# A Mamba block and a mixture of experts on one core: silus and four decays ahead of delta's pre-activation, the input's norm later, the convolution's low part last

## The edit

In rounds with a scan, ScalarE makes `xn1` in slot 10 and `xa` in slot 11, where slots 7 and 9 had them. In slot 3 the two silus of the first expert, and behind them the decays of states 12 to 15 (slots 4 and 5 before), stand ahead of Abs and Relu on delta's pre-activation; the last two rounds with a scan keep their decays in slots 4 and 5. The convolution takes its 24 products term by term: eight taps with both high parts, eight with the low part of the weights, eight with the low part of the input, and waits for the latter only ahead of the 17th.

```diff
+        CONV_TERMS = ((0, 0), (1, 0), (0, 1))
...
-                    for k, (w, a) in enumerate(((0, 0), (1, 0), (0, 1))):
-                        if part == 0 and k == 2:
+                    for k in range(3 * part, 3 * part + 3):
+                        (w, a), tap = CONV_TERMS[k // KC], k % KC
+                        if k == 2 * KC:
                             pe.wait_ge(xnlo_done, b + 1)
-                        last = nc.tensor.matmul(wide(pg, b), convw[w][:, part, :], xnT[a][:, part:part + length(b)],
-                                                start=(part == 0 and k == 0), stop=(part == KC - 1 and k == 2))
+                        last = nc.tensor.matmul(wide(pg, b), convw[w][:, tap, :], xnT[a][:, tap:tap + length(b)],
+                                                start=(k == 0), stop=(k == 3 * KC - 1))
...
-                return {4: (12, 13), 5: (14, 15), 14: (19, 20, 21, 22, 23), 15: (24, 25, 26, 27)}
+                return {3: (12, 13, 14, 15), 14: (19, 20, 21, 22, 23), 15: (24, 25, 26, 27)}
...
+            def decays_and_silu(i, st, n):
+                if n != 3:
+                    for m in decays_before(i).get(n, ()):
+                        b, m = state_at(st, m)
+                        if b is not None:
+                            decay(b, m)
+                for b, e in experts_at(SILU_AT, n, st):
+                    for f in range(FE):
+                        act.wait_ge(ehid_mm, b * NE * FE + e * FE + f + 1)
+                        if b * NE + e >= 2:
+                            act.wait_ge(eout_mm, b * NE + e - 1)
+                        nc.scalar.activation(hm[:, (e % 2) * FE + f, 0:length(b)], wide(pH[f], b), ACT.Silu).then_inc(silu_done, 1)
+                if n == 3:
+                    for m in decays_before(i).get(n, ()):
+                        b, m = state_at(st, m)
+                        if b is not None:
+                            decay(b, m)
...
-                    if norms is not None and n == slot_in(st, 7, 11):
+                    if norms is not None and n == slot_in(st, 10, 11):
...
-                    if norms is not None and n == slot_in(st, 9, 11):
+                    if norms is not None and n == 11:
...
+                    if n == 3:
+                        decays_and_silu(i, st, n)
                     if front is not None and n == 3:
...
+                    if n != 3:
+                        decays_and_silu(i, st, n)
```

## The computation

```python
x = x + attn(layernorm(x))            # attn: x + mamba(layernorm(x)*g+b), then + relu FFN of its layernorm
#   mamba: xin, z = split(x @ in_proj.T)
#          xc = silu(causal depthwise conv of 8 taps(xin) + conv_b)
#          dt, B, C = split(xc @ x_proj.T);  delta = softplus(dt @ dt_proj.T + dt_b)
#          h[n] = exp(delta*A[n]) * h[n] + delta*B[n]*xc        for 16 states n
#          y = (sum_n h[n]*C[n] + D*xc) * silu(z);  out = y @ out_proj.T
x = x + moe(layernorm(x))             # 8 experts, top 2: sum_e cw[e] * (silu(x @ w1[e]) @ w2[e])
```

## Baseline

| | |
|---|---|
| time, median of 3 | 555.26 us (554.74 to 556.87) |
| the profiled execution | 556.06 us, span 554.3 us |
| busy share of the span | PE 78%, DVE 76%, ACT 74%, POOL 73% |
| chain that ended last | POOL 52%, issue 21%, PE 9%, DVE 8%, DMA 6%, ACT 3% |
| one round (L576 at 224.98 us and again at 281.90 us) | 56.9 us |
| a decay, L499 | 663 ns, 144 of them |
| an expert's silu, L615 | 548 ns, 144 of them |
| idle of ScalarE before L584 (delta's pre-activation) | 43.6 us in all, for PE |
| idle of TensorE before L380 (convolution) | 14.1 us, 10.7 of it for POOL's xnT |

### One profiled run, no edit

The page is one execution under the profiler, slowest core; times in us unless marked ns, Lnnn a source line. Parts: engine busy times, 40 slices in busy tenths (PEclk is TensorE's granted clock), DMA queues, the critical chain, the costliest instruction groups (busy, mean ns, idle before and its releaser), DMA issues.

```text
span 554.3 us, 7914 instructions
## 1 busy us (share of the span) xinstructions
PE 432.5 (78%) x2465; PEld 335.4 (61%) x2465; DVE 423.7 (76%) x745; ACT 410.3 (74%) x788; POOL 405.4 (73%) x445
## 2 busy tenths in 40 slices
PE   1726445657579988989889988977897998998986
PEld 0414124225356876677757775866676786887876
DVE  2067988987977799797989799979998887855420
ACT  4498862868199867986798859885977878975663
POOL 3354984788487978796898688878987797786433
PEclk9957557689689999998999989999999999999999
DMA  7661167046504560345215530554154134231000
GB/s 210 201 263 44 31 176 247 4 96 162 200 1 89 142 229 2 78 124 189 88 41 143 170 126 8 147 158 165 22 134 135 37 79 115 76 57 22 20 11 11
DMA packets 20411, 58.89 MB, mean 106 GB/s; under 512 B 2033, under 2 KB 13345, under 8 KB 14737
## 3 DMA queue, kind: packets, MB, share of 16 engines
q1 hardware_dynamic: 16240, 41.60, 21.6%
q0 software_dynamic: 4128, 16.78, 15.2%
HBM read 39.24 MB, written 2.36 MB: 75 GB/s over the span
## 4 chain that ended last, share of the span: by engine, by line
POOL 52%; issue 21%; PE 9%; DVE 8%; DMA 6%; ACT 3%; SPq 1%; POOLq 0%; DVEq 0%; ACTq 0%
POOL hC L894 23%; POOL xs L882 11%; DMA hC<-hC 5%; POOL rstd L872 4%; PE pO L440 3%; PE pG L380 2%; DVE hs L778 2%; POOL hC L902 2%; POOL delta L935 2%; PE pH L430 2%; POOL reld L931 2%; POOL xs L909 1%; POOL ysum L906 1%; POOL vare L869 1%; POOL xs L917 1%
## 5 line engine op out<-in xcount | busy, mean ns | idle before, releaser
L894 POOL TENSOR_TENSOR hC<-hs,hC 128x512 f32<-128x512 f32 (+1 forms) x144 | 173.9, 1233 | 51.6 <-DVE hs L778 51.3
L778 DVE TENSOR_TENSOR_SCAN hs<-dA,pBC 128x512 f32<-128x512 f32 (+1 forms) x128 | 146.0, 1141 | 0.2
L440 PEld LDWEIGHTS pO<-m2w,hm 128*128 128x128 f32 x1024 | 122.2, 192 | 13.2 <-issue 12.1
L440 PE MATMUL pO<-m2w,hm 128*128 128x128 f32 x1024 | 127.2, 276 | 2.3 <-ACT ym L519 1.9
L430 PE MATMUL pH<-x3T,m1wp 128*128 128x512 f32 (+1 forms) x432 | 116.5, 407 | 15.8 <-ACT hm L615 15.7
L882 POOL TENSOR_TENSOR xs<-xs,ym 128x512 f32<-128x512 f32 (+1 forms) x72 | 88.5, 1229 | 34.2 <-ACT ym L519 27.0
L673 DVE TENSOR_TENSOR pBC<-u,pBC 128x512 f32<-128x512 f32 (+1 forms) x144 | 89.8, 624 | 15.7 <-PE pBC L412 15.3
L430 PEld LDWEIGHTS pH<-x3T,m1wp 128*128 128x128 f32 x432 | 76.9, 198 | 36.1 <-ACT hm L615 19.5
L412 PE MATMUL pBC<-bc,sel 96*128 96x512 bf16 (+1 forms) x144 | 57.7, 402 | 47.5 <-DVE hs L778 47.4
L499 ACT ACTIVATE dA<-delta,negA 128x512 f32<-128x512 f32 (+1 forms) x144 | 84.8, 663 | 0.1
L615 ACT ACTIVATE hm<-pH 128x512 f32<-128x512 f32 (+1 forms) x144 | 71.9, 548 | 12.4 <-PE pH L430 11.5
(11 more groups left out here) (101 smaller groups left out, 692.2 us busy)
## 6 DMA issues: line engine op xcount, KB each, us to landing
hC<-crows SPq DMA_DIRECT2D x28, 1024.0 KB, 4.7
hC<-hC POOLq DMA_DIRECT2D x14, 1024.0 KB, 6.9
hC<-crows SPq DMA_DIRECT2D x8, 512.0 KB, 3.9
hC<-hC POOLq DMA_DIRECT2D x4, 512.0 KB, 5.1
out<-xs SPq DMA_DIRECT2D x7, 256.0 KB, 5.2
hid<-in_moe_w SPq DMA_DIRECT2D x1, 1024.0 KB, 6.3
m2w<-in_moe_w SPq DMA_DIRECT2D x1, 1024.0 KB, 8.3
ym<-in_conv_rows SPq DMA_DIRECT2D x1, 512.0 KB
```

The source lines that it names most:

```text
L440: last = nc.tensor.matmul(tok(pO, j), hm[:, (e % 2) * FE + f, j * P:(j + 1) * P], m2w[:, e, f, :], start=(f == 0), stop=(f == FE - 1))
L778: nc.vector.tensor_tensor_scan(hs[:, n % R_H, 0:length(scan)], dA[:, n, 0:length(scan)], wide(B_bank(scan, n), scan), carry[:, n:n + 1] if ...
L894: nc.gpsimd.tensor_tensor(hC[:, n, 0:length(scan)], hs[:, n % R_H, 0:length(scan)], hC[:, n, 0:length(scan)], ALU.mult).then_inc(hC_done, 1)
```

## A guess before measuring

The prediction took VectorE as the tightest engine: 1.7 us less waiting a round, 12 us over seven full rounds' worth, of which 8 us were kept after some came back through the accumulating transfer, giving 547 us, range 539 to 557.

## Timing with the edit

New time over old: 0.975, so faster.

The kernel takes 542.33 us (median; 540.5 to 543.6), beside 556.07 us for the kernel before on the same chip: a ratio of 0.975, with an interval from 0.971 to 0.979. That is 13.7 us less, inside the range given, and more than the 8 us that the sum had kept. The ratios in this text compare fast executions alone, those within 1.5% of their kernel's fastest; of the ten with the norms moved alone these are four.

What follows compares the result with a forecast made beforehand.

Steps and rivals of the forecast that it cites:

- the range given: The whole kernel's forecast time: 539 to 557 us around 547 us.
- the sum: VectorE's waits over seven full rounds' worth: 12 us less, some coming back, 8 us kept as the saving.
- VectorE is the tightest engine: Full rounds of about 57 us: VectorE has few waits over 150 us, so it was taken to be tightest.
- moving the norms carries the gain: ScalarE's norms go behind the B copy, which comes 1.7 us earlier; VectorE loses 5.1 us of waits in three rounds.
- the earlier silu shortens TensorE's wait: Slot 3 on ScalarE: the next expert's silu comes about 1.3 us earlier, shortening TensorE's 2.19 us wait.
- the convolution's order is worth nothing: TensorE's convolution no longer waits for the low part in its first tap; TensorE has slack, so nothing was counted.
- a third comes back through the accumulating transfer: VectorE's wait for that transfer, 3.5 us already, grows by some of the 12 us; 8 us were kept.
- The opposite case: Norms in slots 10 and 11 stall TensorE and VectorE, z's bank is held, 1 us a round: 562 us; slower 0.14.
- the main term: VectorE's waits for ScalarE's B copy and softplus input go: 1.7 us a round, 12 us over seven full rounds' worth.

## Looking back

### Why the prediction was right, and which of its steps was wrong

The main cause is the order in slot 3. With that part alone the kernel took 544.1 us, of 556.1, and the whole change takes 542.3. ScalarE used to stand idle before delta's pre-activation, for 3.17 us in the round read and for 15.7 us over three rounds. Two silus and four decays now run there, ahead of it. In the trace before, the second expert's silu began 10.67 us after the start of delta's product (277.26 against 266.59); with slot 3 alone it began 9.21 us after it (269.62 against 260.41). Most of the gain hangs on that lead of 1.46 us: with slot 3 alone and five small ScalarE operations of 1.2 us put ahead of that silu the kernel took 553.8 us, and with them behind it 553.6 us.

That the two places cost the same tells what the lead is worth to whom. Behind the silu, TensorE kept the earlier silu (it waited 3.0 us for it over five rounds, 8.4 with the operations ahead), and the time was no better. What both places delay is the rest of ScalarE's round: z's silu, the copy of B, the input of the softplus pair (the two VectorE operations on the way to delta) and the later experts' silus. The moved norms bring forward the B copy and what follows it, but not z's silu, and beside the small operations they were worth some 5 us, which points to the B copy and what follows. Which of these it is no run separates.

- **That VectorE is the tightest engine and that its waits set the round: not decided.** In four full rounds the whole change saves 8.98 us, of which 7.25 us is VectorE's idle time and 1.73 us its busy time. But the idle time of an engine with the same work falls whenever a round gets shorter, and TensorE was busy as long (50.6 beside 50.3 us a round).
- **That moving the norms carries the gain: wrong by itself.** The prediction counted the waits for the B copy and the softplus input, 5.1 us in three rounds, as removed by the norms, and scaled them to 12 us over seven; from 145 to 430 us, some five rounds, they came to 6.2 us. With the norms moved alone they fell to 1.5 us, and the kernel took 556.2 us. The B copy came 1.2 us earlier after delta's product in the round read (14.60 us instead of 15.79), not 1.7. VectorE waited for TensorE more (7.5 us, 5.3 before), and the earlier softplus pair ran into GpSimd's operations (VectorE's busy time up 2.57 us in four rounds). That these two ate the gain is argued, not shown.
- **That the earlier silu shortens TensorE's wait: right in size, but it isn't what the order in slot 3 is worth.** 1.3 us were forecast; the lead is 1.46 us, and the wait fell from 2.19 to 0.73 us. The step that failed is treating slot 3 as a side effect on TensorE, worth nothing in the sum. ScalarE does its work in program order, so a lead won in slot 3 reaches the silu, the B copy and the softplus input alike: with slot 3 alone the B copy came 14.34 us after delta's product instead of 15.79, more than the norms brought it forward, and this part gave 12.0 of the 13.7 us.
- **That the convolution's order is worth nothing: right.** Alone it took 557.4 us, a ratio of 1.002 (0.999 to 1.005).
- **That a third comes back through the accumulating transfer: wrong.** VectorE's wait for it was 15.7 us before and 16.5 us after, from 145 to 430 us.
- **The opposite case, norms in slots 10 and 11 in the way and delta's late read holding a bank: didn't come.** VectorE waited 2.3 us in two rounds for the rest of the B copy, and TensorE 0.8 us once for the late read.

The sum gave 8 us and 13.7 came, so the time lay inside the range, in part by luck: the main term was given to the norms, which alone bring nothing, and the part that carries the gain was left out. The moved norms are worth something once slot 3 has been changed: beside the small operations behind the silu they took the kernel from 553.6 to 547.2 us, ahead of it from 553.8 to 548.3. With ScalarE's whole lead they took it only from 544.1 to 542.3 us, which is within what these runs can tell.

Not settled is why the norms bring nothing without the new slot 3. Kernels with it also have the first expert's silu about 3 us earlier, 0.73 us before the start of delta's product instead of 2.22 us behind it in the rounds read, and no run takes that away while it keeps the rest. Nor is it settled what part the collision of the softplus pair with GpSimd has. Of the 44 full rounds in the eleven traces six last under 55 us, two each with slot 3 alone, with the whole change, and with slot 3, the norms and the operations behind the silu. In these six the pair takes 2.5 to 3.0 us. In the others, of 55.5 us and more, it takes 3.8 to 5.1, but for the first round before and with the norms alone (2.9 and 2.8 us, in rounds of 58.9 and 59.1). No run moves the pair by itself, so whether a short pair makes a round short or comes with it is open. It isn't what the norms alone lack: with slot 3, the norms and the operations ahead of the silu, the pair took 4.7 to 5.0 us in all four rounds, and they were 4.4 us shorter in all than with the norms alone. Also open are the 3.1 us that were won before the first full round (it begins at 143.5 us before and 140.4 after; in the runs of parts at 139.5 to 144.2, in no order that follows the change), and why one execution of ten with the norms alone took 547.6 us.

### What to carry to other kernels

Where an in-order engine stands idle for something that comes late, put ready work in front of that wait: it shifts everything that the engine does later in the round, and the gain is to be looked for there, not only at the next wait. A wait that goes away need not give its time back: here 4.7 us of waits went with the norms, and the kernel took as long as before. Test such a lead by giving it back with a small filler at two places, on either side of the work that is thought to carry it; if both cost the same, that work doesn't.

### What the runs showed of the hardware

The softplus pair, VectorE operations with two inputs in SBUF, stretched far when GpSimd had work: the second one took 0.69 us with nothing in the way, and with the norms moved alone 3.35 us while two GpSimd operations of some 1.5 us (1.3 us elsewhere) ran back to back. In two rounds of the kernel after, the second one met only one operation, ahead of GpSimd's issue of the transfer, and took 1.64 us:

```profile
276.95 1.09 DVE L834 SCALAR_TENSOR_TENSOR lnd<-delta,lnd 128x512 f32<-128x512 f32 x1
278.07 1.64 DVE L838 SCALAR_TENSOR_TENSOR lnd<-lnd,u 128x512 f32<-128x512 f32 x1
```

```profile
277.43 1.74 POOL L908 TENSOR_TENSOR hC<-hs,hC 128x512 f32<-128x512 f32 x1
279.11 0.92 POOL L916 DMA_DIRECT2D hC<-hC  x1
```

The pair cost 2.73 us there and 4.70 us with the norms alone. The two rounds after with the short pair last 54.7 us, and those with a long pair (4.70 and 5.08 us) 56.9 and 56.2 us. So whether VectorE meets one GpSimd operation or two decides some 2 us of the pair, which may be why the waits and the time do not go down strictly together.

The Trainium skill, SBUF — State Buffer, "Who interferes with whom", says that a VectorE instruction with two SBUF inputs contends with a GpSimd instruction that reads SBUF, and that the shared ports are an exclusive lock. The traces agree with the contention (0.69 to 3.35 us); that VectorE was held over two GpSimd instructions in a row, though by the record it began 0.03 us before the first of them, goes further than these sentences.
